# Relative positions through memory in whole rows with the mask inside the row, in place of 256-byte pieces

### What does this kernel compute?

```python
def relative_causal_reshape(scores):
    s = scores.shape[-1]                                   # 64
    padded = jnp.pad(scores[..., ::-1], [(0, 0)] * (nd - 1) + [(0, s)])
    tmp = padded.reshape(padded.shape[:-2] + (2 * s * s,))[..., :-s]
    tmp = tmp.reshape(tmp.shape[:-1] + (s, 2 * s - 1))
    return tmp[..., s - 1:]

a = jnp.einsum('bnqh,bnkh->bnqk', q, k) * scale
pos_scores = jnp.einsum('bnqh,nvh->bnqv', q, emb) * scale
a = a + relative_causal_reshape(pos_scores)
a = a + jnp.triu(jnp.full((s, s), -1000.0), k=1)
a = jax.nn.softmax(a, axis=-1)
```

### What does the change do?

Each row of `pos_sb` becomes 8 x 128 elements, with the mask in columns 64 to 127 of each head, set once by a memset. A write sends whole rows of 1,024 elements (4 KB), 512 KB a tile, in place of 8 pieces of 256 bytes a row, 256 KB a tile. A read takes 960 elements in a row (3,840 bytes), with the masked columns between the heads, 240 KB for each of two images, in place of 8 pieces of 256 bytes, 128 KB. The four transfers of the mask and the wait for them are gone, and the load of the second experts' weights (`m1`) is issued ahead of the memset's wait. VectorE adds from a strided view.

```diff
+ROW = 15 * L
-            pos_sb = sb(att, "pos_sb", NREL, 2 * NP, L)
-            rel_sb = sb(att, "rel_sb", NREL, 2 * NP, L)
-            pads = sb(att, "pads", 2 * NP, L)
+            pos_sb = sb(att, "pos_sb", NREL, 2 * NP, 2 * L)
+            rel_sb = sb(att, "rel_sb", NREL, 2 * NP, 2 * L)
...
             for n2 in range(2):
-                sp.dma_start(rel_sb[n2 * L:(n2 + 1) * L, n],
+                sp.dma_start(rel_sb[n2 * L:(n2 + 1) * L, n].rearrange("p h c -> p (h c)")[:, 0:ROW],
                              bass.AP(tensor=rel_dram.tensor, offset=n * P * 1024 + n2 * L * 1024 + L - 1,
-                                     ap=[[1024 - 1, L], [2 * L, 2 * NP], [1, L]])).then_inc(S["rel_in", n], 16)
+                                     ap=[[1024 - 1, L], [1, ROW]])).then_inc(S["rel_in", n], 16)
...
+            sp.dma_start(m1[:], moe1).then_inc(S["in_moe1"], 16)
             sp.wait_ge(S["pads_made"], 1)
-            for n in range(NREL):
-                sp.dma_start(bass.AP(tensor=rel_dram.tensor, offset=n * P * 1024 + L, ap=[[1024, P], [2 * L, 2 * NP], [1, L]]),
-                             pads[:]).then_inc(S["pads_out"], 16)
-            sp.dma_start(m1[:], moe1).then_inc(S["in_moe1"], 16)
-            sp.wait_ge(S["pads_out"], 16 * NREL)
...
-                sp.dma_start(bass.AP(tensor=rel_dram.tensor, offset=n * P * 1024, ap=[[1024, P], [2 * L, 2 * NP], [1, L]]),
-                             pos_sb[:, n]).then_inc(S["rel_out", n], 16)
+                sp.dma_start(bass.AP(tensor=rel_dram.tensor, offset=n * P * 1024, ap=[[1024, P], [1, 1024]]),
+                             pos_sb[:, n].rearrange("p h c -> p (h c)")).then_inc(S["rel_out", n], 16)
...
-                act.activation(pos_sb[:, t % NREL].rearrange("p (b n) c -> p b n c", b=2), both[:, :, :, 1], ACT.Copy)\
+                act.activation(pos_sb[:, t % NREL, :, 0:L].rearrange("p (b n) c -> p b n c", b=2), both[:, :, :, 1], ACT.Copy)\
...
-            dve.memset(pads[:], MASKED).then_inc(S["pads_made"], 1)
+            dve.memset(pos_sb[:, :, :, L:2 * L], MASKED).then_inc(S["pads_made"], 1)
...
-                dve.tensor_tensor(score[:, t % NS], score[:, t % NS], rel_sb[:, t % NREL].rearrange("p (b n) j -> p n b j", b=2),
+                dve.tensor_tensor(score[:, t % NS], score[:, t % NS], rel_sb[:, t % NREL, :, 0:L].rearrange("p (b n) j -> p n b j", b=2),
                                   ALU.add).then_inc(S["rel_added"], 1)
```

More of the change, by code:

```diff
@@ L61, in tower @@
     names = ["dve_step", "in_tok_w0", "in_tok_w1", "in_eps", "in_x0", "in_x1", "in_small", "in_consts", "in_qkv", "in_pos", "in_moe1",
-             "idle_made", "table", "pads_made", "pads_out", "half_made",
+             "idle_made", "table", "pads_made", "half_made",
              "eps_abs", "eps_sqrt", "eps_sign", "eps_root", "noise_outer", "noisy_w", "noisy_b", "pe_bias", "out_bias",
```

### Where does the old version spend its time?

The page is one execution under the profiler, slowest core; times in us unless marked ns, Lnnn a source line. Parts: engine busy times, 40 slices in busy tenths (PEclk is TensorE's granted clock), DMA queues, the critical chain, the costliest instruction groups (busy, mean ns, idle before and its releaser), DMA issues.

```text
span 224.6 us, 4363 instructions
## 1 busy us (share of the span) xinstructions
PE 206.0 (92%) x1543; PEld 157.8 (70%) x1543; DVE 159.0 (71%) x369; ACT 132.7 (59%) x233; POOL 78.9 (35%) x76
## 2 busy tenths in 40 slices
PE   7989999998577999899999999999999889789993
PEld 3356677776466887588888888888888566279973
DVE  4567473697997498977777777777786867894323
ACT  5266656869557586676767676767663332554520
POOL 0007980025436100843434343434342404470000
PEclk9999999999999999999999999999999999999998
DMA  6999307857660000323324132320200000000003
GB/s 169 354 345 324 148 0 146 177 117 160 142 205 0 3 0 3 109 86 73 114 66 126 72 116 72 116 85 10 81 14 0 0 4 0 0 3 0 0 0 96
DMA packets 28066, 19.84 MB, mean 88 GB/s; under 512 B 23696, under 2 KB 25040, under 8 KB 27920
## 3 DMA queue, kind: packets, MB, share of 16 engines
q1 hardware_dynamic: 28048, 19.61, 30.9%
HBM read 15.90 MB, written 3.70 MB: 87 GB/s over the span
## 4 chain that ended last, share of the span: by engine, by line
PE 67%; DVE 16%; ACT 5%; DMA 4%; issue 2%; POOL 2%; SPq 1%; DVEq 0%
PE banks L599 17%; PE banks L601 16%; PE banks L600 16%; PE banks L950 3%; PE banks L709 3%; DMA tw<-tok_w 2%; DMA rel_sb<-rel_dram 2%; PE banks L607 2%; PE banks L972 2%; PE banks L623 2%; PE banks L760 1%; PE banks L852 1%; DVE xn L1069 1%; DVE hid_lo L1171 1%; DVE onehot L1334 1%
## 5 line engine op out<-in xcount | busy, mean ns | idle before, releaser
L492 ACT ACTIVATE banks<-banks,b 128x512 f32<-128x512 f32 x64 | 40.5, 663 | 18.4 <-PE banks L601 16.1
L1171 DVE TENSOR_TENSOR hid_lo<-banks,hid_hi 128x512 fp32r<-128x512 f32 x64 | 40.9, 680 | 0.0
L1180 DVE CAST hid_hi<-banks 128x512 fp32r<-128x512 f32 x32 | 21.9, 685 | 16.3 <-ACT banks L492 16.3
L320 POOL TENSOR_TENSOR w_lo<-raw,w_hi 128x1024 fp32r<-128x1024 f32 x8 | 19.2, 2401 | 26.7 <-ACT w_hi L503 26.0
L599 PE MATMUL banks<-xt_hi,w_hi 128*128 128x512 f32 x64 | 25.6, 400 | 1.0 <-DVE hid_lo L1171 0.9
L338 POOL TENSOR_TENSOR acc<-acc,scaled 128x512 f32<-128x512 f32 x15 | 19.4, 1296 | 18.3 <-DVE scaled L1226 18.1
L601 PE MATMUL banks<-xt_hi,w_lo 128*128 128x512 f32 x64 | 25.5, 398 | 0.0
L599 PE MATMUL banks<-hid_hi,w_hi 128*128 128x512 f32 x64 | 25.3, 396 | 0.0
L601 PE MATMUL banks<-hid_hi,w_lo 128*128 128x512 f32 x64 | 25.3, 396 | 0.0
L600 PE MATMUL banks<-hid_lo,w_hi 128*128 128x512 f32 x64 | 25.3, 396 | 0.0
L600 PE MATMUL banks<-xt_lo,w_hi 128*128 128x512 f32 x64 | 25.2, 394 | 0.0
(11 more groups left out here) (205 smaller groups left out, 422.3 us busy)
## 6 DMA issues: line engine op xcount, KB each, us to landing
raw<-moe SPq DMA_DIRECT2D x8, 512.0 KB, 4.8
comb_bc<-comb_dram SPq DMA_DIRECT2D x8, 512.0 KB, 4.2
m<-moe SPq DMA_DIRECT2D x1, 2060.0 KB, 8.8
rel_dram<-pos_sb SPq DMA_DIRECT2D x8, 256.0 KB, 3.3
rel_sb<-rel_dram SPq DMA_DIRECT2D x16, 128.0 KB, 3.3
x_in<-x_cols SPq DMA_DIRECT2D x2, 512.0 KB, 5.7
rel_dram<-pads SPq DMA_DIRECT2D x4, 256.0 KB, 7.0
qw<-qkv_w SPq DMA_DIRECT2D x1, 768.0 KB, 8.4
```

What stands on the lines that cost most here:

```text
L320: pool.tensor_tensor(w_lo[j][:], raw[j][:], w_hi[j][:].bitcast(F32), ALU.subtract)\
L492: act.activation(bank[ft][:], bank[ft][:], ACT.Silu, bias=b1[j][:, ft:ft + 1]).then_inc(S["silu"], 1)
L1171: dve.tensor_tensor(hid_lo[:, c, ft], bank[ft][:], hid_hi[:, c, ft].bitcast(F32), ALU.subtract)\
L1180: dve.tensor_copy(hid_hi[:, c, 2 * pair + 1], bank[2 * pair + 1][:]).then_inc(S["h_hi"], 1)
```

### How long did it take before?

| what | value |
|---|---|
| profiled execution, its own time | 226.39 us |
| its span | 224.6 us |
| PE / DVE / ACT / POOL busy | 92% / 71% / 59% / 35% |
| chain that ended last, by engine | PE 67%, DVE 16%, ACT 5%, DMA 4% |
| same chain, `rel_sb<-rel_dram` transfers | 2% of the span |
| chain from 25 to 100 us, the same transfers | 6.0% of that stretch |
| DMA packets, all / under 512 B | 28,066 / 23,696 |
| HBM written | 3.70 MB |
| memset of `pads` (512 elements), and VectorE's wait for `eps` that follows | 0.48 us, 1.34 us |
| `rel_dram<-pads`: four issues on SyncE | 8.75 to 16.67 us |

### What was predicted before the run?

PE's projection matmuls were taken to set the pace up to about 50 us, VectorE after that. 227.0 us less 0.3 us from faster transfers, with mask transfers and memset at 0, gave 226.7 us, range 225.2 to 228.8.

### Did it help?

| | before | after |
|---|---|---|
| median of the timed runs | 227.19 us (226.1 to 227.71, 20 runs) | 228.59 us (226.8 to 229.91, 20 runs) |
| profiled execution, its own time / span | 226.39 / 224.6 us | 227.56 / 225.7 us |
| DMA packets | 28,066 | 9,570 |
| moved, written to HBM | 19.84 MB, 3.70 MB | 22.73 MB, 4.75 MB |
| `rel_dram<-pos_sb`, median to landing | 3.3 us | 3.9 us |

What follows compares the result with a forecast made beforehand.

Steps and rivals of the forecast that it cites:

- The bandwidth is about paid back in bytes: Tile writes and reads: 256 KB at 238 GB/s is 1.1 us, 512 KB at 418 is 1.25 us, so transfer time stays.
- the two cancel to a gain of 0.3 us: Up to 1.5 us a leg slower against shorter issues and less contention: a third of the 0.96 us wait gained.
- the warning: A single 512 KB load in 4 KB rows landed after 4.8 us against 3.3 us for a write or read.
- Whatever the early tiles gain or lose is swallowed: Up to about 50 us: VectorE's copies at 48.65 us wait for PE's projection matmuls, so early transfer changes count nothing.
- The wait of 0.96 us for tile 4's read is the prize: VectorE ahead of tile 4's addition at 55.09 us: faster transfers can give back 0.96 us and hardly more.
- The mask transfers and the memset count 0: Mask transfers at 9 to 17 us lie off the chain; the memset's extra 1.4 us fills VectorE's 1.34 us wait.
- The strongest way to the slower side: Tile 4's write and read each 1.5 us later, wait 0.96 + 3.0 us, 230.0 us; slower by over 1%: 0.16.

### Why was the prediction wrong?

The main cause of the 1.5 us: reading whole rows nearly doubles the bytes of a read, from 256 to 480 KB a tile, and the reads of the first four tiles come in one bunch, all issued between 35 and 46 us. They keep the 16 DMA engines busy at 0.87 of their time between 44 and 52 us (0.63 before), and the transfers around and behind them land late: the writes of tiles 3 and 4, the reads of tiles 4 and 5. VectorE takes the tiles one every 3.4 us from about 55 us on with no slack, and waits. With only the reads of tiles 0 to 3 in whole rows (and all writes) the kernel took 229.33 us, 1.0093 of the time before; with only those of tiles 4 to 7 it took 227.01 us, 1.0008; with no reads in rows and all writes in rows 226.94 us, 0.9994; with the reads alone in rows 228.47 us, 1.0049. That the bytes cost, and not the rows, shows with half of each row left out: 226.94 us, 1.0002. The way from the bytes to the late transfers, over full DMA engines, is read from the traces and not isolated by a run: between 44 and 52 us the share is 0.35 to 0.66 in the kernels without a loss and 0.81 to 0.90 in those with one.

Point by point:

- *The bandwidth is about paid back in bytes, so the transfers stay about as long; in favour stand shorter issues and fewer pieces; the two cancel to a gain of 0.3 us.* This is the step that failed. The medians went from 3.3 to 3.9 us for a write and from 3.3 to 4.1 us for a read. The two rates compared were peaks of the queue, 238 and 418 GB/s, the second from the loads at the start; in the stretch of the writes and reads themselves the engines moved 215 to 333 GB/s at shares of 0.84 to 1.04 in the changed kernel. The step held for the write by itself (writes alone in rows: 3.0 us in the median for 512 KB) and failed for the read (reads alone in rows: 4.1 us). The forecast had the warning at hand, a load of 512 KB that landed after 4.8 us, and weighed it as one side of a draw. That pieces are dear was right: with half of each row left out, 256 KB in rows of 2 KB landed after 2.0 us, against 3.3 us in pieces of 256 bytes. The Trainium skill, "DMA: Bandwidth & Descriptors", section "Why small descriptors are slow (HBM only)", names a fixed cost per packet, 27% for 256 bytes; the trace agrees in direction and shows more, though with half rows the other transfers were lighter too.
- *Whatever the early tiles gain or lose is swallowed, because the projection's matmuls on PE set the pace to 50 us.* Wrong, and this is what hid the loss. VectorE's own slack did swallow part: its copies of V moved by no more than 0.9 us in the changed kernel. But the early tiles' transfers share 16 engines and one issuing queue with the later ones, and those have none. In the kernel with only the early reads in rows the write of tile 4 took 5.50 us, and VectorE waited 1.24 us for tile 4 and 2.22 us for tile 5, where it had waited 0.96 and 0 us.
- *The wait of 0.96 us for tile 4's read is the prize; the next addition follows without a wait.* The next addition's read had no slack either: before the change it landed at 58.45 us, just when VectorE had come to it. And the 0.96 us was hardly a wait for the read alone. Before the change GpSimd normalised a tile from 53.59 to 55.03 us, and VectorE's addition started at 55.09 us. With half rows the read was there at 54.00 us; the addition started then, took 1.53 us in place of 0.69, and ended at 55.53 us, against 55.78 us before: 0.25 us gained of 0.96. That lead was still there, 0.27 us, at the last activation of ScalarE, but none can be told in the kernel's time (226.94 us, 1.0002, 0.9984 to 1.002). The Trainium skill, "SBUF — State Buffer", section "SBUF: two separate sides", has VectorE and GpSimd share a port pair that the one that starts first holds for its whole instruction, also against a VectorE operation with two SBUF inputs; the trace agrees: the addition ended 0.54 us behind GpSimd's end at 54.99 us. So even much faster transfers would have brought some 0.3 us at most. That the forecast gain was 0.3 us too is chance: it was taken as a third of the wait.
- *The mask transfers and the memset count 0.* Right: with the reads in pieces and all the rest of the change in place the ratio is 0.9994 (0.9977 to 1.0011). The memset took 1.76 us in place of 0.48 and VectorE's next operation started at 3.18 in place of 3.00 us.
- *The strongest way to the slower side: both legs of tile 4 take 1.5 us more, 230.0 us.* The kind was right, later legs and a longer wait; the place was the early tiles' bytes and the legs that follow them. It was sized at 3.0 us and measured at 1.5 us.

Three other accounts of the whole loss fell. Taking away the collision of GpSimd with tile 2's addition brought the addition from 1.45 to 0.69 us and no gain (229.51 us, 1.0088). Moving tile 1's sum out from behind tile 2's read put PE's transposes from 53.24 to 52.08 us and brought no gain (229.05 us, 1.0084). Holding TensorE's clock with idle matmuls kept it at 1.00 and gave 228.08 us, 1.0063 (1.0029 to 1.0097), which can't be told from the change itself; some tenths of a microsecond may still be the clock's.

What stays open: why the landing differs so much from one execution to the next (the changed kernel scatters from 226.8 to 229.91 us), and how the median execution splits between late writes and late reads. In the profile of the changed kernel, of an execution of 227.56 us, tile 5's addition came 0.65 us late and by another route (the write of tile 2 landed after 4.82 us and its read after 4.35, tile 1's normalisation came 0.76 us late, then PE ran at half clock); the long writes and reads stand in the profiles of the kernels derived from it. That writes and early reads in rows came out above the whole change, 1.0093 (1.0066 to 1.012) against 1.0067 (1.005 to 1.0085), is no difference that the runs can tell: the intervals overlap.

### What carries over to other kernels?

Whole rows in place of 256-byte pieces land sooner if the bytes don't grow with them: here they nearly doubled, and only the version with about the old bytes landed sooner on both legs. Landing sooner is worth time only where a wait is: the doubled writes landed after 3.0 in place of 3.3 us and brought nothing that the runs can tell. A transfer of a tile that has slack can still be on the path, through the engines it shares with the transfers behind it: look at the DMA busy share of the stretch where tiles bunch, before calling a tile's lateness free. And before counting a wait as a prize, look at what else would hold the engine at that moment, above all GpSimd beside VectorE, and at when the next transfer landed, even where the profile shows no wait for it.

### What did the runs show of the hardware?

- A VectorE addition of two tiles in SBUF that starts inside a GpSimd operation ended 0.54 us behind that operation's end, whatever its start: it took 1.53 us with half rows (GpSimd to 54.99, VectorE to 55.53 us) and 1.45 us in the changed kernel (GpSimd to 47.61, VectorE to 48.15 us), in place of 0.69 and 0.65; five more such additions in the other kernels ended 0.54 to 0.56 us behind. Before the change the overlap was 0.24 us at most, and the addition of 61.82 us took 0.78 us: the sign was there, but small. It goes the other way too: a GpSimd normalisation that started inside a VectorE addition or subtraction of this kind took 1.39 or 1.44 us and ended 0.9 us behind VectorE's end (before the change 47.88 behind 46.97, and 55.03 behind 54.13 us); one with no such operation under way took 1.04 us.
- 256 KB written in 128 rows of 2 KB landed after 2.0 us in the median, in 1,024 pieces of 256 bytes after 3.3 us; issuing it took SyncE 0.33 in place of 0.55 us.
- TensorE's granted clock fell to 0.50 (1.2 GHz) for about 3 us after PE had been idle for 2.60 us, in two other kernels after 2.28 and 3.40 us, once for over 6 us after 2.52 us idle (tile 1's sum moved ahead), and once for 3 us after 1.11 us idle that followed another 0.69 us; it stayed at 1.00 through the gaps of up to 1.28 us before the change. The length of the gap alone does not decide it: after 1.61 us idle in the changed kernel, 1.78 us with only the early reads in rows and 1.85 us in the kernel where GpSimd waits for tile 2's addition, it was still 1.00, so why it fell after the 1.11 us stays open. At half clock the same 8 matmuls took 1.92 in place of 1.06 us.
